# A feature-interaction tower on eight cores: factors spread by TensorE from SBUF instead of by DMA through DRAM

**Trace summary.** The page is one execution under the profiler, slowest core; times in us unless marked ns, Lnnn a source line. Parts: engine busy times, 40 slices in busy tenths (PEclk is TensorE's granted clock), DMA queues, the critical chain, the costliest instruction groups (busy, mean ns, idle before and its releaser), DMA issues.

```text
span 227.9 us, 2067 instructions; the slowest of 8 cores (215.2 to 227.9 us)
## 1 busy us (share of the span) xinstructions
PE 178.7 (78%) x694; PEld 125.3 (55%) x694; DVE 147.1 (65%) x112; ACT 104.0 (46%) x130; POOL 157.2 (69%) x73
## 2 busy tenths in 40 slices
PE   0295677700997359999479999999999999999976
PEld 0132555600854254687237669775867857756754
DVE  0140307400995949187599987999999996199541
ACT  2030011102425335087127869768877678348412
POOL 3887888760399645056707867999999999957800
PEclk9999587965589855999979999999999999999999
DMA  4926774460892895679944189458076003600000
GB/s 89 273 24 150 161 191 52 122 228 5 184 300 53 176 226 138 138 182 258 219 108 115 32 181 219 102 114 184 23 154 219 0 0 75 137 1 0 0 0 0
DMA packets 15567, 27.52 MB, mean 121 GB/s; under 512 B 9630, under 2 KB 10745, under 8 KB 13797
## 3 DMA queue, kind: packets, MB, share of 16 engines
q1 hardware_dynamic: 13490, 25.85, 46.7%
q0 software_dynamic: 1280, 0.33, 2.0%
q10 hardware_dynamic: 786, 1.21, 1.9%
HBM read 25.91 MB, written 1.47 MB: 120 GB/s over the span
## 4 chain that ended last, share of the span: by engine, by line
PE 31%; DMA 21%; DVE 16%; issue 13%; another core or an unknown queue 7%; ACT 4%; POOL 4%; SPq 3%; DVEq 0%; ACTq 0%; POOLq 0%
DVE prod L675 10%; PE z L519 10%; DMA x_rot<-x_dram 8%; DMA x_dram<-x 6%; PE z L542 5%; PE z L532 4%; PE z L530 4%; POOL lo L477 4%; DMA x_spread<-x_dram 3%; DMA x_dram<-gathered 3%; PE z L565 2%; DVE half_lo L694 2%; DVE half_prod L685 2%; PE z L555 2%
## 5 line engine op out<-in xcount | busy, mean ns | idle before, releaser
L477 POOL TENSOR_TENSOR lo<-prod,hi 128x2048 fp32r<-128x2048 f32 (+1 forms) x29 | 110.5, 3830 | 45.6 <-ACT hi L791 42.9
L675 DVE TENSOR_TENSOR prod<-x_slice,x_spread 128x2048 f32<-128x2048 f32 (+1 forms) x36 | 68.9, 1927 | 14.5 <-DMA x_spread<-x_dram 12.1
L519 PE MATMUL z<-prod,w_sb 117*128 117x512 f32 (+3 forms) x150 | 64.2, 580 | 14.2 <-DVE prod L675 7.4
L791 ACT CAST hi<-prod 128x2048 fp32r<-128x2048 f32 (+1 forms) x29 | 45.8, 1581 | 23.5 <-DVE prod L675 22.3
L467 POOL DMA_INDIRECT gathered<-table,idx x40 | 46.5, 1162 | 12.9 <-issue 10.2
L519 PEld LDWEIGHTS z<-prod,w_sb 117*128 117x128 f32 (+1 forms) x150 | 32.2, 222 | 38.1 <-issue 26.5
L530 PE MATMUL z<-hi,w_lo 128*128 128x512 f32 (+1 forms) x116 | 42.0, 371 | 0.3 <-ACT hi L791 0.2
L532 PE MATMUL z<-hi,w_hi 128*128 128x512 f32 (+1 forms) x116 | 41.0, 363 | 0.0
L675 DVE TENSOR_TENSOR prod<-x_left,x_rot 117x2048 f32<-117x2048 f32 (+3 forms) x10 | 20.6, 2066 | 23.3 <-DMA x_rot<-x_dram 14.9
L800 ACT CAST half_hi<-half_prod 128x1024 fp32r<-128x1024 f32 (+1 forms) x22 | 18.0, 817 | 37.5 <-DVE half_prod L685 37.4
L542 PE MATMUL z<-lo,w_hi 128*128 128x512 f32 (+1 forms) x116 | 32.0, 398 | 2.4 <-POOL lo L477 2.4
(11 more groups left out here) (42 smaller groups left out, 89.0 us busy)
## 6 DMA issues: line engine op xcount, KB each, us to landing
x_spread<-x_dram SPq DMA_DIRECT2D x6, 1024.0 KB, 7.8
x_spread<-x_dram SPq DMA_DIRECT2D x3, 1280.0 KB, 17.0
x_rot<-x_dram SPq DMA_DIRECT2D x3, 936.0 KB
x_rot<-x_dram SPq DMA_DIRECT2D x3, 702.0 KB
x_spread<-x_dram SPq DMA_DIRECT2D x3, 512.0 KB, 4.8
x_spread<-x_dram SPq DMA_DIRECT2D x2, 640.0 KB, 6.6
prod<-w1s ACTq DMA_DIRECT2D x1, 1024.0 KB
x_spread<-w2s SPq DMA_DIRECT2D x1, 1024.0 KB, 10.3
```

What stands on the lines that cost most here:

```text
L477: nc.gpsimd.tensor_tensor(lo[:, n % LOWS, :, 0:cols], prod[:, FULL_NO[e] % RING, :, 0:cols], hi[:, n % HIGHS, :, 0:cols], ALU.subtract).th ...
L519: mm = nc.tensor.matmul(bank(t, layer), w, prod[0:rows, FULL_NO[e] % RING, k, 0:cols_of(t)], **flags(step, k == 0, c == chunks[-1]))
L675: nc.vector.tensor_tensor(prod[0:rows, n % RING, 0:len(chunks), 0:cols_of(t)], left, right, ALU.mult).then_inc(made, 1)
L791: nc.scalar.copy(hi[:, n % HIGHS, :, 0:cols], prod[:, FULL_NO[e] % RING, :, 0:cols]).then_inc(hi_made, 1)
```

**Old kernel.**

- time, median of 3 runs: 230.65 us (228.38 to 233.81)
- the profiled execution's own time: 229.65 us
- its span, slowest core: 227.9 us
- spans of the eight cores: 215.2 to 227.9 us
- granted TensorE clock, mean of each core: 0.900 to 0.937

**Reference program.**

```python
# e: 1024 x 39 x 16, one row of 16 numbers out of each of 39 tables; all float32
x0 = xk = e
for idx, (W, b) in enumerate(((w0, b0), (w1, b1), (w2, b2))):      # W: 39 x fk x 128, fk = 39, 64, 64
    z = relu(einsum('bhd,bkd,hks->bsd', x0, xk, W) + b[None, :, None])
    if idx != 2:
        xk = z[:, :64, :]              # goes on to the next layer
        direct.append(z[:, 64:, :])    # goes out
    else:
        direct.append(z)
z = concatenate(direct, 1).sum(-1)                                 # 1024 x 256
h = relu(concatenate([z, dense_ctx], 1) @ W_top1 + b_top1)         # 272 x 512
h = relu(h @ W_top2 + b_top2)                                      # 512 x 256
y = h @ W_top3                                                     # 256 x 1
```

**Modification.** TensorE now makes the repeated factors out of SBUF. x0 and each layer's x are kept as two fp32r parts, high on one half of the partitions and low on the other, and one matmul with a matrix of zeros and ones (`select0`, `select`) adds the parts and spreads them into the PSUM buffer `right`, from which VectorE reads. What goes through DRAM is x0's groups of tiles 1 to 4 alone (`spread_x0`); gathered rows are laid out by a DMA from SBUF to SBUF for each fetch (`relay`). Roles are turned: the x0 groups are now the wide factor and a column of x the one that is repeated, so a piece is three groups (1536 elements) or two (1024). Each piece has a kind of its own: W unsplit, P low part by GpSimd, D low part by VectorE, V in PSUM with VectorE. From the fetch with number 10 on, a fetch waits until the one two before it has landed. W1 is loaded whole in two halves, behind the rows of tile 0 and of tile 1, and W2's staging copy later. The order of the pieces is sorted by a number given to each stage.

```diff
+def items_of(t, layer):
+    chunks, n = range(CH0 if layer == 0 else NJ), at_a_time(t)
+    return [chunks[k:k + n] for k in range(0, len(chunks), n)]
+PARTS = (range(0, 3), range(3, NI))
+LEFT_BY_PE = (0, 1)
...
+STAGES = {
+    (0, 0): (-25.5, 0.5), (0, 1): (20, 0.5), (0, 2): (88.5, 0.25), (1, 0): (-2, 2), (1, 1): (50, 2.25),
+    (1, 2): (116, 1.25), (2, 0): (74.5, 0.25), (2, 1): (111.5, 1), (2, 2): (160, 2.5), (3, 0): (91, 0.75),
+    (3, 1): (153.5, 1), (3, 2): (195.5, 2.5), (4, 0): (123, 0.25), (4, 1): (167, 3.25), (4, 2): (229, 4),
+}
+def entries():
+    keyed = [(first + k * step, at, e) for at, (first, step) in STAGES.items() for k, e in enumerate(pieces(*at))]
+    return [e for _, _, e in sorted(keyed)]
...
+KINDS = {
+    (0, 1): "WWDW", (0, 2): "DVDD", (1, 1): "WVWW", (1, 2): "DPDD", (2, 1): "WPWPWWWD", (2, 2): "PPPPPVPV",
+    (3, 1): "WWPVWPWV", (3, 2): "PVPVPVPW", (4, 1): "WWPWPWPW", (4, 2): "PVPVPDDW",
+}
...
+LEAVE_LAG = {
+    (0, 0): 2, (0, 1): 1, (0, 2): 4, (1, 0): 10, (1, 1): 6, (1, 2): 9, (2, 0): 2, (2, 1): 3, (2, 2): 2,
+    (3, 0): 3, (3, 1): 2, (3, 2): 3, (4, 0): 7, (4, 1): 4, (4, 2): 6,
+}
+X_LOW_LAG = {
+    (0, 0): 12, (0, 1): 5, (0, 2): 1, (1, 0): 1, (1, 1): 4, (1, 2): 11, (2, 0): 1, (2, 1): 5, (2, 2): 7,
+    (3, 0): 5, (3, 1): 2, (3, 2): 8, (4, 0): 2, (4, 1): 1, (4, 2): 18,
+}
+TURN = {
+    (0, 0): 0, (0, 1): 2, (0, 2): 0, (1, 0): 0, (1, 1): 4, (1, 2): 6, (2, 0): 4, (2, 1): 2, (2, 2): 21,
+    (3, 0): 3, (3, 1): 8, (3, 2): 5, (4, 0): 0, (4, 1): 1, (4, 2): 10,
+}
+SPLIT_AHEAD = {1: 2, 2: 1, 3: 1, 4: 5}
+AHEAD = {
+    (0, 0): 28, (0, 1): 2, (0, 2): 6, (1, 0): 4, (1, 1): 2, (1, 2): 20, (2, 0): 5, (2, 1): 3, (2, 2): 5,
+    (3, 0): 3, (3, 1): 3, (3, 2): 7, (4, 0): 3, (4, 1): 4, (4, 2): 6,
+}
+LOW_LAG = 1
+SUM_LAG = 5
...
+HIGH_WEIGHTS_LAG = {1: -2, 2: -3}
+HIGH_WEIGHTS_AT = {1: FIRST_OF[0, 1] + HIGH_WEIGHTS_LAG[1], 2: FIRST_OF[1, 1] + HIGH_WEIGHTS_LAG[2]}
+LOW_WEIGHTS_AFTER = {1: 16, 2: 20}
+BY_VECTOR = {1: 0, 2: 1}
+LOW_WEIGHTS_LAG = {1: 39, 2: 7}
+LOW_WEIGHTS_AT = {layer: HIGH_WEIGHTS_AT[layer] + LOW_WEIGHTS_LAG[layer] for layer in (1, 2)}
+SPLIT_TOP_AT = FIRST_OF[2, 1]
+FETCHES_FIRST = 40
+FETCHES_EACH = 3
+FREE_FETCHES = 10
+OUTSTANDING = 2
+W2_AFTER = 10
+LOAD_W2_LAG = 3
+LOAD_W2_AT = SPLIT_AT[1] + LOAD_W2_LAG
+WARM_UPS = 24
...
+            def relay(t, k):
+                n, cols, many = FIRST_FETCH[t] + k, cols_of(t), at_once(t)
+                sp.wait_ge(fetched[n], 16)
+                dst = x0_rows[k * many:(k + 1) * many, t % T_SLOTS, 0:cols].rearrange("f (r d) -> f r d", d=DIM)
+                sp.dma_start(dst, gathered[:, n, :]).then_inc(rows_landed[t], 16)
+            def rows_free(t):
+                if t >= T_SLOTS:
+                    if t - T_SLOTS > 0:
+                        sp.wait_ge(x0_saved[t - T_SLOTS], 16)
+                    if t - T_SLOTS not in LEFT_BY_PE:
+                        sp.wait_ge(left_landed[t - T_SLOTS], 16)
+                    sp.wait_ge(x0_high, t - T_SLOTS + 1)
+                    sp.wait_ge(x0_low, t - T_SLOTS + 1)
+            def save_rows(t):
+                sp.wait_ge(rows_landed[t], 16 * fetches(t))
+                sp.dma_start(x0_dram[t].ap(), x0_rows[:, t % T_SLOTS, 0:cols_of(t)]).then_inc(x0_saved[t], 16)
...
-            def send(t, layer):
-                cols = cols_of(t)
-                on = slice(0, HALF) if layer == 0 else slice(HALF, P)
-                sp.wait_ge(x_ready[layer], t + 1)
-                dst = bass.AP(x_dram[layer][t], 0, [[cols, HALF], [1, cols]])
-                sp.dma_start(dst, x12[on, 0:cols]).then_inc(x_saved[layer], 16)
-            def receive(t, layer):
-                cols, slots = cols_of(t), (1, X2_SLOTS)
-                sp.wait_ge(x_saved[layer], 16 * sent(t + 1, layer))
-                if (t, layer) == (1, 0):
-                    sp.wait_ge(x1_replicated, 1)
-                elif t >= slots[layer]:
-                    wait_made(sp, ENTRIES[LAST_OF[t - slots[layer], layer + 1]])
-                elif (t, layer) == (0, 1):
-                    sp.wait_ge(lo_weights, 2)
-                src = bass.AP(x_dram[layer][t], 0, [[NJ * cols, C], [0, R], [1, NJ * cols]])
-                dst = (x1_spread[:], x2_spread[:, t % X2_SLOTS])[layer].rearrange("p j n -> p (j n)")[:, 0:NJ * cols]
-                sp.dma_start(dst, src).then_inc(x_landed[layer + 1], 16)
-            sp.dma_start(ids_sb, ids_bases).then_inc(ids_landed, 16)
...
+            for t in range(TILES):
+                rows_free(t)
+                for k in range(fetches(t)):
+                    if t > 1 and k == 2:
+                        spread_x0(t - 1)
+                    relay(t, k)
+                if t > 0:
+                    save_rows(t)
+                if t not in LEFT_BY_PE:
+                    left_rows(t)
+            spread_x0(TILES - 1)
+            sp.dma_start(w2_sb[:], w2).then_inc(w2_landed, 16)
+            sp.dma_start(wt1_sb[:], wt1).then_inc(top_landed, 16)
+            sp.dma_start(wt2_sb[:], wt2).then_inc(top_landed, 16)
             sp.dma_start(wt3_sb[:], wt3).then_inc(top_landed, 16)
...
+            def fetch(n):
+                if n >= FREE_FETCHES:
+                    pool.wait_ge(fetched[n - OUTSTANDING], 16)
                 pool.indirect_dma_start(gathered[:, n, :], None, table,
-                                        bass.IndirectOffsetOnAxis(idx[:, n:n + 1], 0)).then_inc(rows_gathered[t], 16)
+                                        bass.IndirectOffsetOnAxis(idx[:, n:n + 1], 0)).then_inc(fetched[n], 16)
...
+            nc.gpsimd.memset(x0_parts[32:HALF, :, :].bitcast(F32), 0.0).then_inc(parts_cleared, 1)
             pool.wait_ge(ids_ready, 1)
             for e in BY_POOL:
                 done = FETCHES_FIRST + FETCHES_EACH * POOL_NO[e]
+                for n in range(0 if POOL_NO[e] == 0 else done - FETCHES_EACH, min(done, FIRST_FETCH[TILES])):
+                    fetch(n)
+                    for layer in (1, 2):
+                        if not BY_VECTOR[layer] and n == LOW_WEIGHTS_AFTER[layer] - 1:
+                            pool.wait_ge(hi_weights[layer], 1)
+                            nc.gpsimd.tensor_tensor(w_lo[layer][:], (w1_sb[:], w2_staged)[layer - 1], w_hi[layer][:],
+                                                    ALU.subtract).then_inc(lo_weights[layer], 1)
...
+            def spread_left(t):
+                pe.wait_ge(x0_high, t + 1)
+                pe.wait_ge(x0_low, t + 1)
+                parts = x0_parts[0:HALF + PADDED, t % T_SLOTS, 0:cols_of(t)]
+                weights = select_left[0:HALF + PADDED].rearrange("k a b -> k (a b)")
+                nc.tensor.matmul(left_bank(t), weights, parts, start=True, stop=True).then_inc(left_made, 1)
+            def spread_groups():
+                parts = x0_parts[0:HALF + PADDED, 0, 0:cols_of(0)]
+                for i, group in enumerate(groups_banks()):
+                    weights = select_groups[0:HALF + PADDED, i].rearrange("k a b -> k (a b)")
+                    mm = nc.tensor.matmul(group, weights, parts, start=True, stop=True)
+                    if i >= NI - 2:
+                        mm.then_inc(groups_made, 1)
+            def spread_item(item):
+                t, layer, i = item
+                n, cols = ITEM_NO[item], cols_of(t)
+                if n >= BANKS:
+                    wait_made(pe, LAST_USE[ITEMS[n - BANKS]])
+                if layer == 0:
+                    pe.wait_ge(x0_high, t + 1)
+                    pe.wait_ge(x0_low, t + 1)
+                    rows, parts = HALF + PADDED, x0_parts[0:HALF + PADDED, t % T_SLOTS, 0:cols]
+                else:
+                    pe.wait_ge(x_high[layer], t + 1)
+                    pe.wait_ge(x_low[layer], t + 1)
+                    rows, parts = P, x_parts[layer][:, t % X_SLOTS, 0:cols]
+                for k, c in enumerate(items_of(t, layer)[i]):
+                    weights = (select0 if layer == 0 else select)[0:rows, c].rearrange("k a b -> k (a b)")
+                    on = slice(0, ROWS0 if layer == 0 else P)
+                    mm = nc.tensor.matmul(right[on, n % BANKS, k * cols:(k + 1) * cols], weights, parts,
+                                          start=True, stop=True)
+                mm.then_inc(item_spread, 1)
...
+            pe.wait_ge(select_ready, 1)
+            for _ in range(WARM_UPS):
+                nc.tensor.matmul(z[1][:], select[:, 0].rearrange("k a b -> k (a b)"),
+                                 select[:].rearrange("k j a b -> k (j a b)"), start=True, stop=True)
+            pe.wait_ge(select_ready, 4)
             pe.wait_ge(w0_summed, 1)
+            spread_left(0)
+            spread = 0
+            for step, (what, e, n) in enumerate(TENSOR_STEPS):
+                while spread < len(ITEMS) and SPREAD_AT[ITEMS[spread]] <= n:
+                    if ITEMS[spread] == (1, 0, 0):
+                        spread_left(1)
+                    spread_item(ITEMS[spread])
+                    spread += 1
```

(145 more changed lines are left out.)

532 lines of the change are left out of this document (251 added, 281 removed).

**Predicted.** TensorE, starved early by factors coming through DRAM, would become nearly level with VectorE; first product at about 20 us, 157 of the fuller engine, 8 of tail and 18 for small tiles and waits gave 203 us, 8 in 10 between 190 and 220.

**After the run.** Change in run time: -7.4%.

The kernel takes 212.98 us (median of 10 runs) against 230.39 us before: a ratio of 0.9256, 95% interval 0.9204 to 0.9308. The profiled execution took 210.87 us, its span is 208.6 us. In some executions, whatever the kernel, the cores of one die are granted a lower clock and take longer (up to 229.09 us here): the ratio is taken from the others, the medians from all.

A forecast was written before the change was run, and what follows sets the result against it.

The forecast's parts named there:

- trips of the factors through DRAM: Before 180 us: factors coming through DRAM starve TensorE, layer 0's first product starting only at 23.58 us after two trips.
- The hole at 45 to 57 us: TensorE in the kernel before: only 0.19 us of work in that stretch, read as starvation by factors coming through DRAM.
- strongest way to the other side: Limited gather delivers tile 2 too late, low clock stays, two holes and dear passes: about 235 us; slower given 0.06.
- The price of an unsplit chunk: TensorE: 512 columns unsplit cost 0.76 us (four take 3.03), against 0.68 split; 83 unsplit chunks counted as 63 us.
- VectorE's 157 us: VectorE's whole load after the change, 142 us of units and some 15 of small work, nearly the same as TensorE's 150.
- VectorE's sum: VectorE's 236 units of 512 elements at 1.22 us for two, written as 142 us, plus some 15 us of small work.
- The allowance for small tiles: 18 us for small tiles 0 and 1, where layer handoffs have little to hide behind, and waits between the full engines.
- the 20 us forecast: TensorE's start: first product at about 20 us, against 23.58 us in the kernel before.
- the tail: End of the kernel: 8 us for the top layers.
- GpSimd's subtractions at 66 us: GpSimd's large subtractions fall from 83.2 us to 66 us, for the 57 units left to it.
- TensorE's spreading at 15 us: TensorE: some 65 added spreading passes take 15 us, within its 150 us after the change.
- TensorE and VectorE would be nearly level: After the change TensorE has 150 us of work and VectorE 157 us, so neither leaves much slack.

**Why the prediction's time held and its cause did not.**

The forecast was 203 us, faster, range 190 to 220; measured were 212.98 us. Direction and range held. The cause that it gave, that trips of the factors through DRAM are what starves TensorE, did not.

**The main cause: the new limit on the gather takes off waits worth 25 us, and the rest of the change makes the kernel one that can bear the limit. Neither half gains alone.** Medians of the four combinations:

| | factors by DMA through DRAM | factors by TensorE, new order and kinds |
|---|---|---|
| gather without limit | 230.39 us | 238.09 us |
| at most two fetches in flight after the first ten | 243.75 us | 212.98 us |

(The upper left kernel took 230.39 to 232.26 us in four measurements. The lower left one also has fewer fetches ahead of GpSimd's first low part and more between the later ones.)

Without the limit, cores of one die wait early on, most of them 8 to 35 us, for semaphore updates that other engines of the same core should have sent long before; with it no such wait is over 6.4 us. In the new kernel without the limit these waits add up to 22 to 31 us on each core of that die, which takes 14 to 29 us more than the other, and they eat up what the rest of the change gives: the other die came to 204.2 us of span, where the undisturbed die of the old kernel takes 219.0.

In the old kernel the limit takes the waits away as well, but the fetches, now held back, are in the way: they held 23% of the span in the chain that ended last, GpSimd waited 36.5 us for them, and VectorE 36.3 us for x0 rows read back from DRAM (core 5). With all loads of factors freed from the gather, another wait took that place: TensorE stood still for 30 us at a stretch for a low part that stood behind waiting fetches in GpSimd's order, and the kernel took 245.12 us. In the new kernel GpSimd waits 24.7 to 31.9 us for fetches too, so it isn't that they land much sooner. What differs is who stands behind them: GpSimd makes no low part of a product before the last fetch is issued, at 83 to 89 us, and none of the other computing engines waits more than 2.6 us for GpSimd. Which part of the rest (spreading by TensorE, order, kinds, the copies from SBUF to SBUF) is needed for this wasn't separated.

**The hole at 45 to 57 us was read as starvation by DRAM trips.** This is the step that failed. TensorE did 0.19 us of work there on the slowest core, but on that core ScalarE was held 13.7 us by an update with no sender in the profile, and DMA was only 0.38 busy. Cores of the other die did 3.2 to 8.2 us of work in the same stretch, so they have a smaller hole, with DMA 0.68 to 0.87 busy. Letting x1 and x2 load without waiting left the undisturbed die where it was (219.7 against 219.0 us of span); letting x0 do so gave it 6 us; both gave 7. The trips were worth at most 7 us to such a core, and to the time of the kernel nothing that is clear: 227.62, 233.86 and 228.36 us against 231.34 to 231.9.

**The limit was named as the danger, never as the gain.** The prediction's strongest way to the other side was a late gather by the limit, at 235 us. That is what happened when the limit was put into the old kernel (243.75 us), not in the change. Nothing in the forecast's sum depends on the limit: it would have given the same 203 us for the new kernel without it, which took 238.09. That the time held is luck in this respect.

**The price of an unsplit chunk was too low.** A chunk (512 columns) that goes to TensorE unsplit in fp32 was priced at 0.76 us, from the starts of four chunks and of what came next. The last part of the last chunk falls behind that start. Single chunks between spreading passes give 0.86 to 0.87, and the old kernel's own trace agrees when it is read one kind further (from 154.46 to 158.81 us, four chunks and four fp32r passes take 4.35 us, or 0.86 a chunk). So TensorE's work (105 split chunks, 83 unsplit ones, the spreading) is 71.5 + 83 x 0.86 + 15 = 158 us and not 150. The sum took VectorE's 157 us as the fuller engine (158 measured busy), so this moved it by 1 us only; but the two are level, and TensorE, the one that never pauses after 90 us, sets the pace: with the spreading passes of the right factors issued twice it had 13.6 us more to do, and the time rose by 11.4.

**A slip in VectorE's sum cost nothing.** 236 units at 1.22 us for two are 144 us, not the 142 that were written. Measured, VectorE's products and low parts were busy for 142.1 us.

**The allowance for small tiles was the term that missed.** The sum had 18 us for the small first tiles and for waits between the engines. In the profile 208.6 - 15.2 (TensorE's first real pass) - 158 - 7.5 (after the last pass on z) leaves 27.9, 10 more, nearly all before 90 us, where windows still show a clock of 0.58 and 0.78; how it divides between low clock and waits wasn't worked out. The start came 4.8 us earlier than the 20 us forecast, the tail 0.5 less, and 4.4 us lie between this span and the median time, for which the sum had no term. With the 1 us of work: -4.8 + 1 + 9.9 - 0.5 + 4.4 makes the 10 us between 203 and 213. Here too errors of both signs met.

**What held.** VectorE's 157 us (157.8 measured), GpSimd's subtractions at 66 us (66.7 measured), TensorE's spreading at 15 us (14.4 by count and full-clock price), and that TensorE and VectorE would be nearly level.

**What stays open.**

What holds up the late updates, and why only one die's cores wait, isn't shown by any row; on one chip it was cores 0 to 3 in the profile of all three kernels without the limit, in other profiles it was the other die. How many fetches in flight it takes wasn't varied, nor which other DMAs, and the limit wasn't tried in the old kernel with all 40 fetches ahead of the low parts. Of the 15 us that an undisturbed core gains (219 to 204 us of span, although TensorE has 19 us more to do), 7 came with loads of factors that wait for nothing; whether the rest is the volume of the reads or the new order and kinds wasn't separated.

**What to carry to other kernels.**

Before a hole is put down to the DMA that runs beside it, compare it over all cores: a wait for an engine on the same core that lasts long after that engine was done, and on one die only, is no data dependence. A limit on indirect fetches can be worth more than the trips that are saved (25 us against at most 7 here), but a fetch that waits must not stand in one engine's order ahead of work that another engine needs. And take the price of a matmul from the start of the first record to the start of what follows another kind, in both orders, since the last part of an unsplit one shows only as the delay of its successor.

**What the hardware showed that was not expected.**

- With 40 indirect fetches of 128 rows of 64 bytes issued one every 1.2 us and not waited for, cores of one die had waits, most of 8 to 35 us, on updates between engines of one core (ScalarE began at 27.43 us on what TensorE had finished at 18.7). With two in flight after the first ten, the longest in any profile was 6.4 us.
- Two fetches took 9 us beside 180 to 257 GB/s of reads, and no more than 2.6 us (43.92 to 46.49 us in the kernel after) with DMA at a share of 0.09.
- An unsplit fp32 chunk of 512 columns costs 0.86 us, a single fp32r pass 0.227: split into three passes it is 0.68, a fifth less.
